# Head sums combined in twos, score rows fetched by DMA, and hand-written step orders in a fused hash-attention, FFN and causal-attention kernel

**Trace summary.** The page is one execution under the profiler, slowest core; times in us unless marked ns, Lnnn a source line. Parts: engine busy times, 40 slices in busy tenths (PEclk is TensorE's granted clock), DMA queues, the critical chain, the costliest instruction groups (busy, mean ns, idle before and its releaser), DMA issues.

```text
span 136.0 us, 3303 instructions; the slowest of 8 cores (131.3 to 136.0 us)
## 1 busy us (share of the span) xinstructions
PE 119.4 (88%) x1141; PEld 64.7 (48%) x1141; DVE 93.0 (68%) x388; ACT 94.0 (69%) x166; POOL 24.5 (18%) x39
## 2 busy tenths in 40 slices
PE   6869979899999979499899999989999699699980
PEld 2234522443335635243344545534575578477970
DVE  2865793786588359655966654688577998896750
ACT  3345896889996659336988999789782727558460
POOL 3460043200002003100521000025000331710300
PEclk9999977999999999757999999999999999999998
DMA  3970000000021300000000000000000000000111
GB/s 84 212 174 0 0 2 0 5 5 0 0 67 55 112 4 5 2 0 0 5 0 0 5 0 0 0 5 2 0 7 0 0 28 15 0 0 0 39 43 51
DMA packets 2676, 3.15 MB, mean 23 GB/s; under 512 B 352, under 2 KB 2144, under 8 KB 2656
## 3 DMA queue, kind: packets, MB, share of 16 engines
q1 hardware_dynamic: 2656, 2.91, 8.6%
HBM read 2.12 MB, written 0.79 MB: 21 GB/s over the span
## 4 chain that ended last, share of the span: by engine, by line
PE 47%; DVE 19%; ACT 11%; issue 8%; DMA 6%; SPq 4%; POOL 2%; DVEq 0%; ACTq 0%; POOLq 0%
PE banks L730 15%; ACT e_buf L903 8%; PE banks L712 7%; SPq L1330 3%; PE banks L822 3%; PE banks L741 3%; DVE xn L566 3%; PE banks L777 2%; PE banks L634 2%; DMA k<-halves_dram 2%; PE banks L789 2%; DMA x_all<-x 2%; DVE stats L959 2%; DMA halves_dram<-lo 2%; DVE neg_max L1212 1%
## 5 line engine op out<-in xcount | busy, mean ns | idle before, releaser
L903 ACT ACTIVATE e_buf<-banks 128x1024 f32<-128x1024 f32 x64 | 62.8, 1032 | 13.7 <-PE banks L712 13.4
L730 PE MATMUL banks<-e_buf,v_aug 128*32 128x256 f32 x512 | 36.7, 408 | 0.3 <-POOL v_aug L574 0.3
L559 POOL TENSOR_TENSOR rstd<-var_eps,minus_half 128x2 f32<-128x2 f32 (+2 forms) x18 | 12.1, 673 | 79.2 <-DVE var_eps L972 79.1
L712 PE MATMUL banks<-q,k 32*128 32x256 f16 x256 | 21.5, 281 | 2.4 <-ACT e_buf L903 2.0
L730 PEld LDWEIGHTS banks<-e_buf,v_aug 128*32 128x32 f32 x512 | 14.1, 113 | 13.5 <-issue 7.7
L712 PEld LDWEIGHTS banks<-q,k 32*128 32x128 f16 x256 | 6.6, 94 | 20.1 <-ACT e_buf L903 14.7
L1095 DVE COPY u_sb<-banks 128x256 f32<-128x256 f32 x16 | 6.8, 424 | 10.1 <-PE banks L730 9.9
L566 DVE TENSOR_SCALAR xn<-x_all,mean_var,rstd 128x128 f32<-128x128 f32 x32 | 10.2, 355 | 1.5 <-POOL rstd L559 1.4
L741 PE MATMUL banks<-ident,u_sb 128*128 128x128 f32 x32 | 6.9, 299 | 2.6 <-DVE u_sb L1095 2.6
L959 DVE BATCH_NORM_STATS2 stats<-x_all 128x6 f32<-128x128 f32 x32 | 7.8, 283 | 1.7 <-DMA x_all<-x 1.5
L634 PE MATMUL banks<-ident,xn 128*128 128x128 f32 x32 | 7.0, 292 | 1.7 <-DVE xn L566 1.6
(11 more groups left out here) (132 smaller groups left out, 201.6 us busy)
## 6 DMA issues: line engine op xcount, KB each, us to landing
k<-halves_dram SPq DMA_DIRECT2D x8, 64.0 KB, 2.4
rest_in<-w_rest SPq DMA_DIRECT2D x1, 448.0 KB, 6.9
out<-x_all SPq DMA_DIRECT2D x3, 128.0 KB, 1.9
attn_in<-w_attn SPq DMA_DIRECT2D x1, 277.0 KB, 3.7
x_all<-x SPq DMA_DIRECT2D x2, 128.0 KB, 2.6
select_in<-select SPq DMA_DIRECT2D x1, 256.0 KB, 4.2
x_all<-x SPq DMA_DIRECT2D x1, 256.0 KB, 5.7
halves_dram<-hi SPq DMA_DIRECT2D x1, 128.0 KB, 2.3
```

Source lines behind the costliest of these rows:

```text
L559: nc.gpsimd.tensor_tensor(rstd[:, N.i, b, tiles], var_eps[:, N.i, b, tiles], minus_half[:, 0:len(ts)], ALU.pow).then_inc(N.pow_ready, 1)
L712: last = nc.tensor.matmul(s_buf[pair][:, h, r * u.width:(r + 1) * u.width], k16[own, u.b, q, (kt0 + r) * P:(kt0 + r + 1) * P], q16[own, u. ...
L730: last = nc.tensor.matmul(to[32 * h:32 * h + 32, 0:u.width], v_aug[:, u.b, kt, q * HQ + h, :], e_buf[:, n % E_BUFS, h, r * u.width:(r + 1) ...
L903: nc.scalar.activation(e_buf[:, n % E_BUFS, 2 * pair:2 * pair + 2, :], s_buf[pair], ACT.Exp, scale=SCALE_A / SPLIT ** 2).then_inc(HA.exp_d ...
```

**Timings so far.**

| | before |
|---|---|
| time, median of 3 (lowest to highest) | 139.36 us (139.06 to 139.38) |
| profiled execution: span of the slowest core | 136.0 us (cores 131.3 to 136.0) |
| busy: TensorE / VectorE / ScalarE / GpSimd | 119.4 / 93.0 / 94.0 / 24.5 us |
| core 2 (slowest) and core 5 (fastest): span, granted clock | 136.0 us, 0.958 and 131.3 us, 1.000 |
| first and last exponential of hash attention on the chain that ended last | 14.06 us, about 99 us |
| chain that ended last, by engine | PE 47%, DVE 19%, ACT 11%, issue 8%, DMA 6%, SPq 4% |
| load of `k16` from DRAM, issue to landing | x8, 64 KB each, 2.4 us |

**Task.**

```python
x = x + attn_a(_layernorm(x))     # 16 heads of width 8; L = 512, DIM = 128 per sequence
x = x + ffn(_layernorm(x))        # F1
x = x + attn_b(_layernorm(x))     # causal, one head of width 128
x = x + ffn(_layernorm(x))        # F2, same weights as F1

# attn_a: qk is both query and key; a pair of tokens is masked unless a hash bit agrees
qk = hidden @ qk_w.T + qk_b;  v = hidden @ v_w.T + v_b
scores = einsum('bhqd,bhkd->bhqk', qkh, qkh) / sqrt(DH) + where(hq == hk, 0, -10000)
ctx = softmax(scores) @ vh
# ffn: xr, xk mix x with the token before it
out = sigmoid(xr @ W_r) * (square(relu(xk @ W_k)) @ W_v)
```

**Patch.**

- `q16` and `k16` of the third and fourth head quad of the first sequence and of all quads of the second are read from DRAM, where high and low parts now stand in five places a head, so that one read gives the `k16` order and another, shifted by one place, the `q16` order. Their selecting products, copies and shuffles are gone (6 shuffles of 128x512 in all).
- Sums of two head quads of a unit share a PSUM bank and are copied, turned and combined in one go; the last two quads of the last unit stay single. 16 groups become 9.
- The epsilon of the norms comes in through a third, constant part of the statistics, so the `var_eps` instruction is gone.
- The square behind the relu moves from ScalarE to VectorE.
- The orders of TensorE, VectorE, ScalarE and GpSimd are lists of their own, no longer sorted from slots.

```diff
-            timed.append((at + 0.1, ("evac", i, q, n)))
-            timed += with_fine([(at + COMB_LAG, ("comb", i, q))], COMB_STEPS, COMB_FINE)
...
+GROUPS = [(i, qs) for i in range(4) for qs in ((0, 1), (2, 3))][:-1] + [(3, (2,)), (3, (3,))]
+TENSOR_ORDER = """
...
+pair:0.0 pair:0.1 pre_n2:0 pair:1.0 pair:1.1 pre_v:0 pre_len:0 pair:2.0 pair:2.1 pre_turn:2 pair:3.0 pair:3.1 pv:0.0
+pair:4.0 pair:4.1 pv:0.1 pv:1.0 pair:5.0 pv:1.1 pv:2.0 evac:0 pv:2.1 pair:5.1 pair:6.0 pre_proj:2 pair:6.1 pv:3.0 pv:3.1
...
+SELECTS = [(0, 0, 0, 2), (0, 0, 2, 2), (0, 1, 0, 4)]
+HI_AT, LO_AT = (0, 1, 4), (2, 3)
+FETCHED = [(0, 2), (0, 3)] + [(1, q) for q in range(NQ)]
...
-                    pe.wait_ge(*k16_at(u.b, selects_through(u.b, q, kt0 + u.keys_a_bank - 1)))
-                    pe.wait_ge(HA.q16_ready, selects_through(u.b, q, u.ts.stop - 1))
+                    if (u.b, q) in FETCHED:
+                        pe.wait_ge(rows_loaded[q], 32 * sum(fq == q for fb, fq in FETCHED if fb <= u.b))
+                    else:
+                        pe.wait_ge(HA.k16_ready, selects_through(u.b, q, kt0 + u.keys_a_bank - 1))
+                        pe.wait_ge(HA.q16_ready, selects_through(u.b, q, u.ts.stop - 1))
...
-                            last = nc.tensor.matmul(to[32 * h:32 * h + 32, 0:u.width], v_aug[:, u.b, kt, q * HQ + h, :],
+                            last = nc.tensor.matmul(to[32 * h:32 * h + 32, at * u.width:(at + 1) * u.width], v_aug[:, u.b, kt, q * HQ + h, :],
...
-                    nc.vector.tensor_copy(u_sb[:, g % 2, 0:u.width], bank_of(plan, ("sums", g))[:, 0:u.width]).then_inc(HA.u_evac, 1)
+                    nc.vector.tensor_copy(u_sb[:, g % 2, 0:wide], bank_of(plan, ("sums", g))[:, 0:wide]).then_inc(HA.u_evac, 1)
...
-                    nc.scalar.activation(act_k[:, u.b, u.cols], act_k[:, u.b, u.cols], ACT.Square).then_inc(N.act_ready, 1)
+                    nc.vector.tensor_tensor(kept, kept, kept, ALU.mult).then_inc(N.act_ready, 1)
...
-            nc.vector.tensor_scalar(var_eps[:, N.i, b, tiles], mean_var[:, N.i, b, tiles, 1], EPS, None, ALU.add).then_inc(N.stats_ready, 1)
+            ch.inc(nc.vector.memset(groups[:, :, 6:8], 0.0))
+            ch.inc(nc.vector.memset(groups[:, :, 8:9], EPS * D))
...
+            def fetch(eng, b):
+                eng.wait_ge(HA.hi_ready, pieces_through(b))
+                for place in HI_AT:
+                    eng.dma_start(halves_dram[b, :, place], hi[:, b, :]).then_inc(HA.halves_stored, 16)
+                eng.wait_ge(HA.lo_ready, pieces_through(b))
+                for place in LO_AT:
+                    eng.dma_start(halves_dram[b, :, place], lo[:, b, :]).then_inc(HA.halves_stored, 16)
+                eng.wait_ge(HA.halves_stored, 16 * len(HI_AT + LO_AT) * (b + 1))
+                for q in (fq for fb, fq in FETCHED if fb == b):
+                    of_group = halves_dram[b, q * HQ:(q + 1) * HQ]
+                    if (b - 1, q) in FETCHED:
+                        eng.wait_ge(rows_loaded[q], 32)
+                    for rows, start in ((k16, 0), (q16, 1)):
+                        eng.dma_start(rows[:, b, q, :], of_group[:, start:start + 4].rearrange("h g i n -> h (g i) n")).then_inc(rows_loaded[q], 16)
```

More of the change, by code:

```diff
@@ new lines, with quads, steps_of @@
+pre_bits:1 c_norm:0 c_xn:0 f_norm:F1.1 v_bias:1 f_norm:F1.2 c_norm:1 c_norm:2 c_xn:1 f_norm:F1.3 f_norm:F1.4 f_norm:F2.0
+c_norm:3 c_norm:4 c_xn:2 c_xn:3 c_xn:4 f_norm:F2.1 f_norm:F2.2 f_norm:F2.3 f_norm:F2.4
+"""
+def quads():
+    return [(i, q, kt) for i, (_, _, tiles, _) in enumerate(UNITS) for q in range(NQ) for kt in range(0, 4, 4 // tiles)]
+def steps_of(text):
+    steps = []
+    for word in text.split():
+        name, _, rest = word.partition(":")
+        steps.append((name,) + tuple(int(x) if x.isdigit() else x for x in rest.split(".") if x))
+    return steps
@@ L151, with __init__ @@
              "f_v": 1, "c_turn": 1, "c_q": 1, "c_k": 1, "c_v": 1, "c_score": 1, "c_pturn": 1, "c_pv": 1}
-    def __init__(self, units, rest, timed, work_banks, vector_shift={}, scalar_shift={}):
+    def __init__(self, units, rest, orders, work_banks):
         def numbered(units):
@@ L157, in __init__ @@
         self.units, self.rest = numbered(units), numbered(rest)
[L159 to L169, removed]
+        self.order, self.vector_order, self.scalar_order, self.pool_order = orders
+        for order in orders:
             passed = {}
@@ L172, in __init__ @@
                 kind, unit = (step[:2], step[2:]) if step[0].startswith("f_") else (step[:1], step[1:])
-                assert step[0] == "pair" or passed.get(kind, ()) <= unit, step
+                assert passed.get(kind, ()) <= unit, step
                 passed[kind] = unit
         groups = [step for step in self.vector_order if step[0].startswith("comb")]
-        assert all(step[0] == (("comb",) + COMB_STEPS)[n % 5] for n, step in enumerate(groups))
+        assert all(step[0] == (("comb",) + COMB_STEPS)[n % 5] for n, step in enumerate(groups)), groups
         self.pairs = [step for step in self.order if step[0] == "pair"]
@@ L191, in __init__, with group_of, opens_group, last_quad @@
                 for k in range(2):
-                    last[2 * step[4] + k] = (step, 0)
+                    last[2 * step[2] + k] = (step, 0)
                 if step == self.pairs[-1]:
                     free += [0, 1, 2, 3]
-            elif step[0] == "pv" and step[3] + step[5] == 0:
-                take((("sums", self.units[step[1]].i * NQ + step[2]), 0))
+            elif step[0] == "pv" and step[2] == 0 and opens_group(step[1]):
+                take((("sums", group_of(step[1])[0]), 0))
             elif step[0] == "evac":
-                free.append(self.bank[("sums", step[1] * NQ + step[2]), 0])
-            by_dma = step[0] == "pre_sel" and SELECTS[step[1]][0] > 0
-            for k in range(0 if by_dma else self.BANKS.get(step[0], 0)):
+                free.append(self.bank[("sums", step[1]), 0])
+            for k in range(self.BANKS.get(step[0], 0)):
                 free.append(take((step, k)))
 PIECES = [Piece(0, 0, 2), Piece(0, 2, 2), Piece(1, 0, 4)]
-SELECTS = [(0, 0, 0, 2), (0, 0, 2, 2), (0, 1, 0, 4), (0, 2, 0, 4), (0, 3, 0, 4)] + [(1, q, 0, 4) for q in range(NQ)]
+SELECTS = [(0, 0, 0, 2), (0, 0, 2, 2), (0, 1, 0, 4)]
+HI_AT, LO_AT = (0, 1, 4), (2, 3)
+FETCHED = [(0, 2), (0, 3)] + [(1, q) for q in range(NQ)]
+def group_of(n):
+    i, q, _ = quads()[n]
+    return next((g, qs.index(q)) for g, (gi, qs) in enumerate(GROUPS) if gi == i and q in qs)
+def opens_group(n):
+    i, q, kt = quads()[n]
+    return kt == 0 and group_of(n)[1] == 0
+def last_quad(g):
+    i, qs = GROUPS[g]
+    return max(n for n, (qi, q, _) in enumerate(quads()) if qi == i and q == qs[-1])
 def pieces_through(b):
@@ L217, in selects_through @@
     return 1 + max(n for n, (sb_, sq, t0, tiles) in enumerate(SELECTS) if (sb_, sq) == (b, q) and t0 <= t)
[L220 to L230, removed]
@@ L233, in rest_steps @@
[L233 to L251, removed]
@@ L254, in bounded_plan @@
[L254 to L266, removed]
-            for kt in range(0, T, each):
-                quads.append((i, q, kt))
-            ends[i, q] = len(quads) - 1
-    for n, (i, q, kt) in enumerate(quads):
-        b, t0, _, _ = units[i]
-        for pair in range(2):
-            timed.append((2 * n + pair, ("pair", i, q, kt, pair, n)))
-        for half in range(2):
-            at = max(2 * n + PV_LAG, PV_START + 2 * PV_RATE * n) + PV_GAP * half
-            timed.append((at, ("pv", i, q, kt, n, half)))
-        if ends[i, q] == n:
-            timed.append((at + 0.1, ("evac", i, q, n)))
-            timed += with_fine([(at + COMB_LAG, ("comb", i, q))], COMB_STEPS, COMB_FINE)
-            if q == NQ - 1:
-                for u, (unit, start, gaps, fine) in enumerate(REST):
-                    if unit[0] == b and t0 <= unit[1] < t0 + units[i][2]:
-                        timed += rest_steps(u, at + COMB_LAG + COMB_FINE[-1] + start, range(unit[1], unit[1] + unit[2]), gaps, fine)
-    return Plan(units, [unit for unit, *_ in REST], timed, (5, 6, 7, 4), VECTOR_SHIFT, SCALAR_SHIFT)
@@ L287, in general_plan, with bounded_plan @@
+def bounded_plan():
+    return Plan(UNITS, REST, [steps_of(text) for text in (TENSOR_ORDER, VECTOR_ORDER, SCALAR_ORDER, POOL_ORDER)], (5, 6, 7, 4))
 def general_plan(batches, T):
     units = [(b, 0, T, ()) for b in range(batches)]
-    timed = [(-1, step) for step in (("pre_norm", 0), ("pre_norm", 1), ("pre_xn", 0), ("pre_turn", 0), ("pre_xn", 1), ("pre_turn", 1),
-                                     ("hash_weights",), ("hash_sums",), ("fold",))]
+    order = [("pre_norm", 0), ("pre_norm", 1), ("pre_xn", 0), ("pre_turn", 0), ("pre_xn", 1), ("pre_turn", 1),
+             ("hash_weights",), ("hash_sums",), ("fold",)]
@@ L292, in general_plan @@
     for b in range(batches):
         if b > 0:
-            timed += [(0, (name, 2)) for name in ("pre_norm", "pre_xn", "pre_turn")]
```

(101 more changed lines are left out.)

186 lines of the change are left out of this document (84 added, 102 removed), and 21 rows, old and new, of tables (REST, SCALAR_SHIFT, SLOTS, VECTOR_SHIFT).

**Estimate beforehand.** The prediction took TensorE to bound the kernel up to about 99 us, then a chain of short steps over all engines; 1 + 1.5 + 0.6, about 3 us off 139.36, gave 136.3 us, 8 in 10 between 132.8 and 139.6.

**After the run.** Change in run time: -10.3%.

The changed kernel takes 124.67 us, the median of 5 runs; the kernel before took 139.06 us beside it. The ratio is 0.8968, with a 95% interval of 0.8906 to 0.903: 14.4 us, or about 10%, are gone.

The account below looks back on a forecast made before the run.

Parts of the forecast that it names:

- Up to about 99 us bound by TensorE.: Until about 99 us TensorE was taken as the bound, busy 13.50 of 14 and 19.12 of 20 us around the middle.
- the selecting products (1 us): On TensorE's path, the selecting products of two head quads go away, saving about 1 us.
- visible gaps and lost clock (1.5 us): TensorE's 3 us idle at 40 to 60 us and clock loss there (2.0 and 1.6 us) shrink, counted as 1.5 us.
- The second sequence's rows start some quads sooner; 1.5 us.: Second sequence's rows through DRAM start some quads sooner, without shuffles behind; TensorE idling and lost clock shrink, 1.5 us.
- Some 8 us of VectorE time are no bound by themselves.: Some 8 us of VectorE work removed was no bound by itself, since VectorE has a third of the window free.
- Part of the clock lost at 40 to 80 us comes back.: At 40 to 80 us, clock 0.90 and 0.92, part of 2.0 and 1.6 us lost should return, within the 1.5 us.
- The tail behind the last quad loses 0.6 us.: In the chain behind the last quad, three norms lose the epsilon step and its hand-over, 0.2 us each, 0.6 us.
- The danger named, rows of the first sequence too late, 141.5 us.: First sequence's rows through DRAM come late, TensorE idles, its clock falls: about 141.5 us; chance of slower 0.17.
- orders that queue urgent steps behind wide ones: Other half of the slower case: new orders queue urgent VectorE steps behind wide combinations; with late rows about 141.5 us.

**Why the prediction was wrong.**

The forecast was 136.3 us, 3 us less than before; the time is 124.67 us, 14.4 us less. The direction was right, the size off by nearly five times.

**The main cause.** The score products no longer stand on TensorE behind steps that are not ready, and it took the new orders and the lighter pieces together to get there. From 13 us on, the exponentials of hash attention run on ScalarE one after another; on the slowest core the stretch from the first to the last of them shrank from 86.2 to 74.3 us, and in it the time in which an exponential waited for its score products from 13.4 to 5.2 us. With all pieces of the change kept and the old orders on all engines the time was 136.58 us; with the new orders and none of the pieces it was 134.5 us. Pieces alone 2.3 us, orders alone 3.6, both 14.4: about 8.5 us come only from the two together. Put the other way, the new orders are worth about 12 us where the pieces are in, and the pieces about 10 where the new orders are in. The 8.5 us are an upper bound, since in both kernels steps had to be placed in orders that were not made for them, and a better placing may exist. That the place of the score products alone can set the time is shown by the kernel that keeps every instruction of the changed one and has only the relative order of score steps and value steps on TensorE put back to that of before: it took 143.37 us, with 23.3 us of such waits.

**"Up to about 99 us bound by TensorE."** This was the step that failed. TensorE was busy 79.42 of the 86.2 us, and so the forecast allowed a gain only for the selecting products (1 us) and for visible gaps and lost clock (1.5 us); the stretch lost 11.9 us. In the changed kernel it has TensorE busy 71.27 us with 870 matmuls instead of 878: 8.15 us less busy time, of which the selecting products are 1.5 and the clock at most 1.5 (0.94 of 86.2 us, now 0.95 of 74.3). Over the whole span the products with the values, 512 in both kernels, went from 36.7 to 34.3 us, the score products from 21.5 to 20.1, the turns of the sums from 6.9 to 5.2. The order alone moves such time: with only the mixing of score and value steps put back, TensorE was busy 76.01 us in the stretch with 872 matmuls. So does the grouping: with single groups put back in the new orders, the turns took 6.8 us again. Busy time that changes with order and grouping is no bound. The Trainium skill's page "Perfetto Trace Analysis", section Identifying the Most-Contended Engine, says that the share of time in which matmuls are shown busy is not a good measure of how near a kernel is to its roofline, since pipelined matmul instructions look smaller in the trace; the trace agrees that such busy time is no limit, with 92% of the stretch shown busy before and 8.15 us of that gone for nearly the same instructions.

What a forecast could have read was ScalarE's side: 16.1 us idle in the stretch, 13.4 us of it in 14 waits for score products, the longest 3.8 us. In every kernel measured here the stretch less these waits is 69 to 73 us on the slowest core (72.8 before, 69.1 after, 70.7 with the old orders, 69.3 with only the mixing put back), while the stretch itself runs from 74.3 to 92.9 us: the kernels differ above all by the waits for scores. Orders and pieces together decide those: with the new orders the waits were still 13.7 us without the pieces and 13.0 with only the groups single again.

**"The second sequence's rows start some quads sooner; 1.5 us."** They did not: the stores to DRAM began 1.8 us sooner, but five of them took the place of two, and the first read was issued at 41.49 us before and at 41.63 us after. Nor were the rows worth anything measurable: with the old way of making them, and its shuffles placed early enough on VectorE, the kernel took 124.97 us, 0.3 us more (1.4 by the ratios to the kernel before), with intervals that overlap. The wait of TensorE at 54 us that this term counted was real (2.12 us, for a copy that VectorE did late, behind a wait of 1.80 us for the rows), and it is gone; but the 3.8 us that ScalarE lost by it were one of 14 such waits, 13.4 us in all.

**"Some 8 us of VectorE time are no bound by themselves."** This held only under the old orders, where all pieces brought 2.3 us; under the new ones they brought about 10. VectorE lost more than forecast, 12.1 us of busy time (93.0 to 80.9), and combining in twos was the largest part: with single groups put back into the new orders VectorE was busy 88.7 us, and the kernel took 129.68 us, up to 5.0 us more, with 13.0 us of waits for scores. How much of the rest the epsilon instruction and the square brought is open, as neither was put back alone.

**"Part of the clock lost at 40 to 80 us comes back."** There it did: 0.90 and 0.92 became 1.00. But 20 to 30 us, 0.90 before, came down to 0.74, behind a 2.10 us wait of TensorE for a shuffle, and the mean over the span stayed, 0.958 before and 0.955 after.

**"The tail behind the last quad loses 0.6 us."** From the start of the last exponential to the end it lost 1.0 us, of the forecast's size. Its parts were not taken apart, so that the sizes agree may be luck.

**The danger named, rows of the first sequence too late, 141.5 us.** It did not come: no wait of TensorE for fetched rows is among the changed kernel's waits. The other half of that sentence, orders that queue urgent steps behind wide ones, is what cost time wherever a step stood in a poor place: 130.82 us against 124.97 us for three shuffles a few places apart.

**What to carry to other kernels.**

Where two in-order engines feed each other through a few buffers (here two for the scores), ask of the busier one not how busy it is but what stands in its list ahead of the step that the other waits for; add up those waits (here 13.4 us) as the price of the order. A change that takes away work and a change of order can each be worth little (2.3 and 3.6 us) and much together (14.4 us), so when both come at once, neither is priced alone. When a piece is undone for a test, its steps have to be placed as well as the others', or the test measures the placing: three shuffles moved by a few places were 5.9 us.

**What the runs showed of the hardware.**

A wait of TensorE can be paid twice, as a gap and as a lower clock behind it. On the slowest core of the kernel before it waited 2.12 us, up to 56.4 us, for a copy of sums by VectorE, and the windows of 10 us (length; busy of PE, PEld, DVE, ACT, POOL with the number of instructions; clock, DMA share, GB/s) show 0.81 and 0.85 of the clock, 3.4 us of full-speed time lost:

```profile
50.00:60.00 10.00, 7.82 (x65) 3.98 (x66) 7.71 (x30) 5.07 (x8) 1.72 (x2) 0.81 0.01 2
60.00:70.00 10.00, 9.33 (x110) 3.90 (x110) 6.81 (x29) 7.70 (x10) 2.65 (x3) 0.85 0.01 2
```

After, it waited 2.10 us for a shuffle:

```profile
16.16 0.39 PE L684 MATMUL banks<-longest_diag,w_sq 16*128 16x16 f32 x2
18.65 0.74 PE L713 MATMUL banks<-q,k 32*128 32x256 f16 x8 [2.10 <-DVE q L1038]
```

and of the windows of 10 us of the kernel after (the same columns)

```profile
20.00:30.00 10.00, 9.20 (x98) 3.02 (x100) 3.37 (x12) 7.88 (x10) 1.72 (x2) 0.74 0.11 35
30.00:40.00 10.00, 9.95 (x150) 4.16 (x142) 3.22 (x8) 9.17 (x11) 0.00 (x0) 1.00 0.17 45
```

the one behind the wait has 0.74 of the clock and 98 matmuls, the next 1.00 and 150. While the clock is down, 16 products with the values take 1.94 us and at the full clock 1.07, a ratio of 1.8, near that of its two levels, 1.2 and 2.4 GHz. From 26 us to the last exponential the core shown of the kernel after has the full clock, and no wait of TensorE for another engine is shown there.

The length of a wait alone does not tell whether the clock falls. On seven of the eight cores of the kernel before, that wait for the copy was 2.0 to 2.1 us, and the clock was at 0.50 behind it; on core 5 it was 1.7 us, the clock stayed at 1.00, and the span was 131.3 us against 134.2 to 136.0 on the others. But on core 2 the clock had fallen once before, at 18 to 22 us (busy of TensorE, then the clock),

```profile
18.00:20.00 2.00, 1.66 (x11) 0.66 0.00 0
20.00:22.00 2.00, 2.00 (x24) 0.50 0.00 0
```

and there the longest wait shown since 14 us is 0.54 us. Core 3 fell there too; the six other cores, with waits of 0.5 to 0.9 us, kept the full clock. Why some fell and others not is not shown.
